# The first attention of a four-layer block, rewritten as one unrolled stage that shares a block with its feed-forward

### Which function is being tuned?

```python
x = x + tanh(g_xattn[0]) * L0_xattn(ctx, LN(x), mask)     # LN here has no gain; the next lines have one

def L0_xattn(x, latents, mask, ...):
    xn = layernorm(x, ln_x_g, ln_x_b)
    ln = layernorm(latents, ln_l_g, ln_l_b)
    q = ln @ W_q
    kv = concatenate([xn @ W_kv, ln @ W_kv], axis=1)
    k, v = (kv[..., :INNER], kv[..., INNER:])
    qn = rmsnorm(heads(q), q_gamma) * SCALE
    kn = rmsnorm(heads(k), k_gamma)
    sim = einsum('bhid,bhjd->bhij', qn, kn)
    sim = where(mask of the context, the latents all visible, sim, neg)
    out = einsum('bhij,bhjd->bhid', softmax(sim), heads(v))
    return out @ W_out + b_out
```

### What does the change do?

`latent_attention` computes the whole first attention as one stage, unrolled over the 16 blocks with a fixed lag of each operation, and stands in one block with the feed-forward and the second attention: `k.stages(a0, f0, ab1)`. `x` is also loaded transposed, and the tokens aren't normalised: the gain and the subtraction of the mean are folded into the weights (`centre`, `gained`), the product of the raw tokens is scaled by the token's root as it leaves PSUM (`put`), and a row from the bias is added. The two layer norms of the latents become one root of a combined variance. The norms of the queries go into the scale of the exponential, those of the keys into a multiplication on GpSimd, where the roots are taken too, for two blocks at a time (`norms`, `keys`). The mask comes in by a product of one row into PSUM ahead of the scores. The values are gathered transposed, so that one product by `W_out` for each head follows, and the sum of the exponentials divides as each head is added to `x`. The norm for the feed-forward follows two blocks at a time (`NormalisedTail`, which the other attentions use already). The diff, cut:

```diff
+            half = T // 2
+            sp.dma_start(k.mask0[:, :], d["mask0"]).then_inc(k.loaded["mask"], 16)
+            sp.dma_start(k.x[:, 0:half], d["x"][:, 0:half]).then_inc(k.loaded["x"], 16)
+            sp.dma_start(k.x[:, half:T], d["x"][:, half:T]).then_inc(k.loaded["second_x"], 16)
+            sp.dma_start(k.cols[:, :], d["cols"]).then_inc(k.loaded["first"], 16)
+            for n in ("wq0", "wkv0"):
+                sp.dma_start(k.w[n][:, :], d[n]).then_inc(k.loaded["first"], 16)
+            sp.dma_start(k.ctx_tok[:, 0:half], d["ctx"][:, 0:half]).then_inc(k.loaded["ctx"], 16)
+            sp.dma_start(k.ctx_tok[:, half:T], d["ctx"][:, half:T]).then_inc(k.loaded["second_ctx"], 16)
+            sp.dma_start(k.xnt[:, :], d["xt"]).then_inc(k.loaded["xt"], 16)
+            sp.dma_start(k.ctxt[:, :], d["ctxt"]).then_inc(k.loaded["ctxt"], 16)
+            sp.dma_start(k.rows[:, :], d["rows"]).then_inc(k.loaded["rows"], 16)
+            sp.dma_start(k.w["wo0"][:, :], d["wo0"]).then_inc(k.loaded["rows"], 16)
...
+def latent_attention(k):
...
+    after = NormalisedTail(k, a, S, lambda n: bank[6] if n < 6 else bank[4], 2)
+    STEPS = NB + 7
...
+    def slot(n):
+        n %= 9
+        return k.big[n // 3][:, n % 3 * 640:n % 3 * 640 + 640]
...
+    def tensor(pe):
+        def weights():
+            pe.wait_ge(S["gained"], 6)
+            pe.wait_ge(S["made"], 1)
+            pe.matmul(bank[0][:, 0:384], centre, gained[:, 0:384], start=True, stop=True)
+            pe.matmul(bank[1][:, 0:256], centre, gained[:, 384:640], start=True, stop=True).then_inc(S["centred"], 1)
+            for c, w in enumerate((wkv[:, P:2 * P], wq[:, :], wkv[:, 0:P])):
+                pe.matmul(bank[2][:, c * P:(c + 1) * P], shifts[:, 0, :], w, start=True, stop=True)
+            pe.matmul(bank[3][:, 0:256], shifts[:, 1, :], wkv[:, :], start=True, stop=True).then_inc(S["centred"], 1)
+        def project(n):
+            of = slice(n * P, (n + 1) * P)
+            if n == 0:
+                pe.wait_ge(k.loaded["xt"], 16)
+                pe.wait_ge(S["set"], 4)
+            else:
+                pe.wait_ge(S["put"], n)
+            pe.matmul(bank[n % 2][:, 0:384], k.xnt[:, of], own_w, start=True, stop=True)
+            if n == 0:
+                pe.wait_ge(k.loaded["ctxt"], 16)
+            pe.matmul(bank[2][:, 0:256], k.ctxt[:, of], other_w, start=True, stop=True).then_inc(S["proj"], 1)
+        def turn(n):
+            pe.wait_ge(S["key"], n + 1)
+            if n:
+                pe.wait_ge(S["tq"], n)
+            if n >= 3:
+                pe.wait_ge(S["half"], n - 2)
+            for to, at in enumerate((128, 384, 256)):
+                mm = pe.transpose(bank[3][:, to * P:(to + 1) * P], slot(n)[:, at:at + P], k.ident[:, :])
+            mm.then_inc(S["turn"], 1)
+        def score(n):
+            if n == 0:
+                pe.wait_ge(S["mask"], 2)
+                pe.wait_ge(S["made"], 4)
+            else:
+                pe.wait_ge(S["exp"], n)
+            for h in range(2):
+                pe.matmul(bank[4 + h][:, 0:256], k.pick[0:1, 0, :], mask[:, n, :, :].rearrange("p h c -> p (h c)"),
+                          start=True, stop=False)
+            pe.wait_ge(S["tq"], n + 1)
+            for h in range(2):
+                r = slice(64 * h, 64 * h + 64)
+                mm = pe.matmul(bank[4 + h][:, 0:256], qt[r, n % 2, :], kt[r, n % 2, :], start=False, stop=True)
+            mm.then_inc(S["score"], 1)
+        def turn_weights(n):
+            pe.wait_ge(S["exp"], n + 1)
+            if n:
+                pe.wait_ge(S["pt"], n)
+            if n >= 4 and n % 2 == 0 and (n - 4) // 2 < 6:
+                pe.wait_ge(S["kept"], (n - 4) // 2 + 1)
+            for c in range(4):
+                mm = pe.transpose(bank[6][:, c * P:(c + 1) * P], prob[:, n % 2, c * P:(c + 1) * P], k.ident[:, :])
+            mm.then_inc(S["pturn"], 1)
+        def gather(n):
+            pe.wait_ge(S["pt"], n + 1)
+            if n:
+                pe.wait_ge(S["added"], n)
+            for half, at in enumerate((512, 0)):
+                for h in range(2):
+                    mm = pe.matmul(bank[7][64 * h:64 * h + 64, 0:P], slot(n)[:, at + 64 * h:at + 64 * h + 64],
+                                   probt[:, n % 2, (2 * h + half) * P:(2 * h + half + 1) * P],
+                                   start=half == 0, stop=half == 1, skip_group_check=True)
+            mm.then_inc(S["pv"], 1)
+        def out(n):
+            pe.wait_ge(S["o"], n + 1)
+            pe.wait_ge(S["tq"], min(NB, n + 3))
+            if n == 0:
+                pe.wait_ge(S["fixed"], 1)
+            for h in range(2):
+                r, y = slice(64 * h, 64 * h + 64), (bank[3][:, 384:512], bank[7][:, P:2 * P])[h]
+                mm = pe.matmul(y, ot[r, n % 2, :], wo[r, :], start=True, stop=True)
+            mm.then_inc(S["out"], 1)
+        weights()
+        yield
+        for s in range(STEPS - 1):
+            if 0 <= s - 6 < NB:
+                out(s - 6)
+            if 0 <= s - 5 < NB:
+                turn_weights(s - 5)
+            if s < NB:
+                project(s)
+            if 0 <= s - 3 < NB:
+                turn(s - 3)
+            if 0 <= s - 5 < NB:
+                gather(s - 5)
+            if 0 <= s - 3 < NB:
+                score(s - 3)
+            if s >= 8 and s % 2 == 0:
+                pe.wait_ge(S["pt"], min(NB, s - 4))
+                after.turn(pe, (s - 8) // 2)
+        yield
+        after.turn(pe, NB // 2 - 1)
+    def scalar(act):
+        def weights():
+            act.wait_ge(k.loaded["first"], 48)
+            for at, w, gain in ((0, wkv[:, P:2 * P], "ln_l_g"), (P, wq[:, :], "ln_l_g"), (2 * P, wkv[:, 0:P], "ln_l_g"),
+                                (3 * P, wkv[:, :], "ln_x_g")):
+                act.activation(gained[:, at:at + w.shape[1]], w, ACT.Copy, scale=k.col(gain)).then_inc(S["gained"], 1)
...
+        def square(n):
+            act.wait_ge(S["put"], n + 1)
+            if n >= 2:
+                act.wait_ge(S["sum"], n - 1)
+            act.activation(sq[:, n % 2, :], slot(n)[:, 128:512], ACT.Square).then_inc(S["sq"], 1)
+        def exponential(n):
+            act.wait_ge(S["shift"], n + 1)
+            if n >= 2:
+                act.wait_ge(S["pturn"], n - 1)
+                act.wait_ge(S["inv"], n - 1)
+            for h in range(2):
+                ins = act.activation(prob[:, n % 2, 256 * h:256 * h + 256], bank[4 + h][:, 0:256], ACT.Exp,
+                                     scale=norm[:, 6 * n + h:6 * n + h + 1], bias=shift[:, n % 2, h:h + 1],
+                                     accum_out=rsum[:, n % 2, h:h + 1])
+            ins.then_inc(S["exp"], 1)
+        def keep_weights(n):
+            act.wait_ge(S["pturn"], n + 1)
+            if n >= 2:
+                act.wait_ge(S["pv"], n - 1)
+            act.activation(probt[:, n % 2, :], bank[6][:, :], ACT.Copy).then_inc(S["pt"], 1)
+        def keep_turned(n):
+            act.wait_ge(S["turn"], n + 1)
+            if n == 0:
+                act.wait_ge(S["fixed"], 1)
+            if n >= 2:
+                act.wait_ge(S["score"], n - 1)
+            act.activation(qt[:, n % 2, :], bank[3][:, 0:P], ACT.Copy, scale=k.col("q_gamma"))
+            act.activation(kt[:, n % 2, :], bank[3][:, P:3 * P], ACT.Copy).then_inc(S["tq"], 1)
+        def keep_gathered(n):
+            act.wait_ge(S["pv"], n + 1)
+            if n >= 2:
+                act.wait_ge(S["out"], n - 1)
+            act.activation(ot[:, n % 2, :], bank[7][:, 0:P], ACT.Copy).then_inc(S["o"], 1)
+        weights()
+        act.wait_ge(S["stats"], 7)
+        act.activation(std, var, ACT.Sqrt).then_inc(S["rooted"], 1)
+        act.wait_ge(k.loaded["rows"], 32)
+        act.activation(k.gate[:, :], k.rows[:, R_G:R_G + 8], ACT.Tanh).then_inc(S["gates"], 1)
+        yield
+        for s in range(STEPS - 1):
+            if s >= 9 and s % 2 == 1:
+                after.keep(act, (s - 9) // 2)
+            if 0 <= s - 1 < NB:
+                square(s - 1)
+            if 0 <= s - 4 < NB:
+                exponential(s - 4)
+            if 0 <= s - 5 < NB:
+                keep_weights(s - 5)
+            if 0 <= s - 3 < NB:
+                keep_turned(s - 3)
+            if 0 <= s - 5 < NB:
+                keep_gathered(s - 5)
+            if s >= 8 and s % 2 == 0:
+                after.scale(act, (s - 8) // 2)
+        yield
+        after.scale(act, NB // 2 - 1)
+        after.keep(act, NB // 2 - 1)
+    def vector(dve):
+        def roots():
+            for n in range(2 * NB):
+                if n % 8 == 0:
+                    dve.wait_ge(k.loaded[("x", "second_x", "ctx", "second_ctx")[n // 8]], 16)
+                src, b = (k.x, k.ctx_tok)[n // NB], n % NB
+                ins = dve.bn_stats(bn[:, n, :], src[:, b * P:(b + 1) * P])
+            link(ins)
...
+            dve.wait_ge(S["rooted"], 1)
+            link(dve.reciprocal(root, std))
...
+        def put(n):
```

(136 more changed lines are left out.)

581 lines of the change are left out of this document (131 added, 450 removed).

### What did one profiled run look like?

How to read it: one execution, slowest core, us unless ns; L and a number is a source line. 1 busy time by engine, 2 the same in 40 slices (tenths; PEclk the granted TensorE clock), 3 DMA queues, 4 the chain that set the end, 5 groups by cost and what they waited for, 6 DMA issues and landing times. The chain is left out here.

```text
span 1220.1 us, 24686 instructions
## 1 busy us (share of the span) xinstructions
PE 1116.6 (92%) x9741; PEld 835.1 (68%) x9757; DVE 767.4 (63%) x1577; ACT 711.3 (58%) x1303; POOL 410.7 (34%) x606
## 2 busy tenths in 40 slices
PE   1779799889999999999999889998969998999998
PEld 0568457878888888888887556664556764466667
DVE  5857656655565565566555149896468995745554
ACT  2569552156566666666666456777537877644440
POOL 0200001123323323443444353431464452644441
PEclk9979899999999999999999899999989999999999
DMA  4500000100000000000000000000000000033320
GB/s 178 207 1 1 1 1 1 71 1 1 1 2 1 2 1 1 2 2 2 1 1 2 1 1 2 2 2 2 1 1 2 2 2 1 5 89 101 91 85 19
DMA packets 13120, 27.09 MB, mean 22 GB/s; under 512 B 2608, under 2 KB 4944, under 8 KB 12112
## 3 DMA queue, kind: packets, MB, share of 16 engines
q1 hardware_dynamic: 13008, 25.54, 6.4%
HBM read 24.28 MB, written 1.25 MB: 21 GB/s over the span
## 5 line engine op out<-in xcount | busy, mean ns | idle before, releaser
L1294 POOL TENSOR_TENSOR work<-work 128x1024 f32<-128x1024 f32 x64 | 121.3, 1896 | 267.0 <-DVE work L1388 267.0
L1375 DVE TENSOR_REDUCE work<-psum 128x8 f32<-128x1024 f32 x64 | 78.0, 1219 | 86.5 <-PE psum L1174 86.5
L1316 ACT ACTIVATE work<-work 128x1024 f32<-128x1024 f32 x64 | 67.4, 1053 | 95.8 <-DVE work L1379 95.8
L1386 DVE TENSOR_REDUCE work<-work 128x8 f32<-128x1024 f32 x64 | 77.4, 1210 | 70.6 <-ACT work L1316 70.6
L1753 PEld LDWEIGHTS psum<-w_down,work 128*128 128x128 f32 x768 | 99.4, 191 | 28.8 <-issue 27.3
L1753 PE MATMUL psum<-w_down,work 128*128 128x128 f32 x768 | 100.6, 275 | 1.1 <-DVE x L1870 0.7
L1039 ACT ACTIVATE work<-psum 128x512 f32<-128x512 f32 x128 | 72.8, 596 | 46.2 <-PE psum L908 45.3
L1079 DVE TENSOR_REDUCE work<-psum 128x8 f32<-128x1024 f32 x64 | 75.2, 1217 | 22.0 <-PE psum L894 22.0
L908 PEld LDWEIGHTS psum<-ident,work 128*128 128x128 f32 x512 | 56.9, 142 | 44.4 <-ACT work L1036 21.8
L908 PE MATMUL psum<-ident,work 128*128 128x128 f32 x512 | 75.7, 281 | 7.5 <-ACT work L1039 5.9
L1379 DVE TENSOR_TENSOR work<-psum,work 128x1024 f32<-128x1024 f32 x64 | 78.4, 1225 | 6.4
(11 more groups left out here) (342 smaller groups left out, 2647.0 us busy)
## 6 DMA issues: line engine op xcount, KB each, us to landing
work<-chosen SPq DMA_DIRECT2D x80, 128.0 KB, 3.0
x<-in_x SPq DMA_DIRECT2D x1, 1024.0 KB, 4.8
ctx_tok<-in_ctx SPq DMA_DIRECT2D x1, 1024.0 KB, 6.8
ctxt<-in_ctxt SPq DMA_DIRECT2D x1, 1024.0 KB, 10.2
mask<-in_mask SPq DMA_DIRECT2D x1, 1024.0 KB, 7.1
w_down<-in_down SPq DMA_DIRECT2D x1, 1024.0 KB, 6.2
ctx_tok<-in_g SPq DMA_DIRECT2D x1, 1024.0 KB, 4.6
big<-in_u SPq DMA_DIRECT2D x1, 1024.0 KB, 7.4
```

The source lines that it names most:

```text
L1294: pool.tensor_tensor(prob[:, u % 2, h, :], prob[:, u % 2, h, :], rinv[:, u % 2, h].unsqueeze(2).broadcast_to([P, 8, P]), ALU.mult)\
L1316: act.activation(p, p, ACT.Exp).then_inc(S["exp"], 1)
L1375: dve.tensor_reduce(nmax[:, u % 2, h], s, AX.X, ALU.max, negate=True).then_inc(S["max"], 1)
L1386: dve.tensor_reduce(rsum[:, u % 2, h], prob[:, u % 2, h, :], AX.X, ALU.add).then_inc(S["sum"], 1)
```

### How fast was the old version?

| | us |
|---|---|
| median of 3 runs | 1222.13 (1221.99 to 1222.42) |
| the profiled execution, its own time | 1221.81 |
| its span | 1220.1 |
| TensorE busy | 1116.6 (92%) |
| VectorE busy | 767.4 (63%) |
| ScalarE busy | 711.3 (58%) |
| GpSimd busy | 410.7 (34%) |

### What was predicted before the run?

TensorE bounds the feed-forward, which waits for the attention: 20 + 15 + 70 + 9 us end that stage near 114 instead of 142.5; 28.5 + 2 = 30.5 saved, 1222 - 30.5 = 1191.5 us, range 1178 to 1206.

### What happened to the run time?

Faster: a run takes 1.7% less time than it did.

The changed kernel takes 1201.29 us (1199.11 to 1201.84, four runs) beside 1222.06 for the kernel before: 20.8 us less, a ratio of 0.9827 with a 95% interval of 0.9808 to 0.9845. The forecast was 1191.5 us, with a range of 1178 to 1206.

The account below looks back on a forecast made before the run.

Parts of the forecast that it names:

- whatever moves that start moves the end by as much: Feed-forward, bound by TensorE: its first product starts at 142.49 us, and the full 30.5 us saved passes to the end.
- The rounds: New attention stage: a loop through ScalarE, TensorE and VectorE, 4.35 us plus some 0.35, so 4.7 us; fifteen take 70.
- signals: Within each round of the new attention stage: some 0.35 us for signals between engines, on top of 4.35 us.
- Setup: Start of the new attention stage: 20 us of loads, statistics and roots.
- Fill: New attention stage, before the first exponential: 15 us while the pipeline fills.
- Ending: New attention stage: 9 us from the last exponential's start down to the transposed tokens for the feed-forward.
- The hand-over: From attention to feed-forward: some 2 us saved, as first routing products and projections stand ahead of the stage's end.
- The strongest rival: New stage's gaps keep TensorE's clock near half speed: stage ends near 152 us, time about 1230; chance of slower 0.04.

### Why the forecast held in direction, and which of its terms were off

The forecast was 30.5 us less, and 20.8 less were measured, 1.7%. It gave 0.94 to faster and 0.02 to the same; if changes within 2% are called the same, those chances were far too sure.

**What made the kernel faster.** The forecast said that the feed-forward starts only when the whole first attention is done, and that whatever moves that start moves the end by as much. This held, but for 0.9 us. Layer norms, projections and attention were five stages behind barriers and ended at 142.2 us; as one stage they ended at 122.5, and the feed-forward's long run of products came 23.6 us earlier, of which the span kept 22.7. The main cause is the merging inside the attention: two passes over the 16 blocks, 37.1 us for projections and 59.0 for attention, became one of fifteen rounds of 4.68 us, 70.1 us, and an ending of 14.0, and the norms (11.8, 14.1 and 8.5 us) became a setup and some small operations in the rounds. It is not the shared block with the feed-forward: with the attention put in a block of its own the kernel took 1201.49 us, beside 1201.29. In the trace of that run the feed-forward's long run started 9.9 us behind the last store instead of 3.9, and 3.8 us later in all, of which 1.5 were left at the end of the span and none in the median. How much of the gain is the merging of the passes, and how much the folding of the norms into the weights, no run separates.

**The rounds: right in size, half right in reason, and so in part by luck.** A round was forecast at 4.7 us, as a loop from the exponential over ScalarE's copies, TensorE's scores and VectorE's maximum back to it, 4.35 us of work and 0.35 for signals. It measured 4.68. One round in the changed kernel's timeline, and the start of the next:

```profile
66.03 0.56 ACT L521 ACTIVATE work<-psum,work 128x256 f32<-128x256 f32 x1 [1.25 <-DVE work L650]
...
67.13 0.59 ACT L530 ACTIVATE work<-psum 128x512 f32<-128x512 f32 x1
67.77 0.66 PE L457 MATMUL psum<-work,big 128*64 128x128 f32 x8 [0.57 <-ACT work L530]
67.85 0.40 ACT L539 ACTIVATE work<-psum 128x256 f32<-128x256 f32 x1
68.36 0.39 PE L433 MATMUL psum<-negb,pick 1*128 1x256 bf16 x2
68.68 0.70 PE L438 MATMUL psum<-work 64*128 64x256 f32 x4
...
69.42 0.69 DVE L646 TENSOR_REDUCE work<-psum 128x2 f32<-128x512 f32 x1 [0.76 <-PE psum L438]
70.22 0.16 DVE L650 TENSOR_TENSOR work<-work 128x2 f32<-128x2 f32 x1
70.34 0.52 ACT L513 ACTIVATE work<-big 128x384 f32<-128x384 f32 x1
70.75 0.56 ACT L521 ACTIVATE work<-psum,work 128x256 f32<-128x256 f32 x1
...
71.66 1.19 POOL L711 TENSOR_TENSOR big<-big,work 128x256 f32<-128x256 f32 x2
...
72.33 0.55 PE L423 MATMUL psum<-ident,big 128*128 128x128 f32 x3
```

The loop is there, but in this round two things stand in it that the forecast did not have. TensorE reaches the scores behind the gather of another block and the product of the mask (67.77 to 68.68), not behind ScalarE's copy, which had ended at 68.25. And the shift was ready at 70.38, while the exponential began at 70.75, since ScalarE squares a later block first (70.34). These parts happen to weigh as much as what they replace: the gather and the mask 0.9 us where the forecast had 0.75 for two copies, the squaring 0.37 where it had 0.35 for signals, for which it showed no row; and the two exponentials fill 1.10 us (66.03 to 67.13) where it had 1.35. In the next round the copies wait for a turned block, which TensorE turns only when GpSimd has scaled the keys (71.66 to 72.33). With the columns of the maximum halved, 0.27 us off the loop, the round shown stayed at 4.72 us and the next fell from 4.71 to 4.44, and so on in turn, about 0.14 us a round. With the power on GpSimd, 2.1 us, taken out, pairs of rounds lost 0.2 to 0.3 us, in the same one of the two. So no one wait sets the pace: ScalarE's order in one round, and the chain of keys, scores and maximum in the other, end within 0.3 us of each other. TensorE is not idle behind them either, with 8.9 of the 10 us from 70 to 80 busy.

**Setup: a step that failed.** 20 us were forecast for loads, statistics and roots, up to the first block, with no row behind the figure; it was 24. Nothing in the forecast stands for the fact that GpSimd's fills run beside VectorE in the new stage. VectorE's first operation took 3.54 us beside a fill of 3.50, and the cast behind it 2.21 us, where it took 0.69 in the kernel before. With the fills moved ahead of the stage the first block left PSUM 3.2 us earlier. The kernel took 1197.74 us, 3.6 less, but in that trace the stage ended 1.4 us later than in the changed kernel, at a granted clock of 0.50, so the 3.2 us are shown in the setup and not at the end. The Trainium skill has this rule in "SBUF — State Buffer", section "Who interferes with whom": VectorE's copies, casts and tensor_scalar in a mode with two ports share a pair of SBUF ports with GpSimd, and whichever starts first holds it for its whole instruction. By that rule the fill, 0.04 us ahead, blocks the operation up to its own end, and the trace agrees: 10.66 us for the one and 10.58 for the other.

**Fill: close by luck.** 15 us were forecast, with no working shown, and 14.3 measured. But TensorE's products took twice as long there (1.65 us for the 384 columns of a projection at 25 us, 0.81 from 42 us on), so that a block came every 3.6 us. How long that lasts differs between executions: with the attention in a block of its own a projection took 0.91 at 36.45 us already, and the second exponential came at 40.99 us instead of 42.81. With idle products on TensorE closing one gap of 0.95 us the product behind it fell from 1.62 to 0.81 us, and after 4.63 us of standing still it was 1.65 again. The Trainium skill describes such a gate in "TensorE: Matmul & The Clock Gate", section "What's actually happening", with two levels of 1.2 and 2.4 GHz, the lower one after idling, and these durations agree with it.

**Ending: the largest miss.** 9 us were forecast from the last exponential's start to the stored tokens, and it was 14.0. The forecast gave no working for its 9 us. The steps are in program order, and the last block's turned weights wait behind the output product of the block before (111.23), its own output product behind the turning of an earlier pair (114.84 to 115.18), and the last scaling on ScalarE stands behind the feed-forward's first activations (the second of them starts at 120.20, the scaling at 120.70), though its root was ready at 119.69. The root on GpSimd is 2.6 us of the ending (117.09 to 119.69). With the attention in a block of its own, without those activations, the ending took 13.3 us.

**The hand-over** was worth 3.9 us, where 2 were forecast: the feed-forward's long run starts 3.9 us behind the last store, and 7.8 before.

**What the sum missed at the end.** Up to the hand-over the terms close: of the 30.5 us forecast, 4.0 went in the setup and 5.0 in the ending, 0.7 came back in the fill and 1.9 at the hand-over, which leaves 24 beside the 23.6 measured. The forecast passed on its whole gain. In the traces it is 23.6 us at the hand-over and 22.7 at the end, and the median is 2.2 us above the profiled execution. The mean granted clock was 0.984 in that execution and 0.969 to 0.970 in the other three. About half of that difference may be no difference in speed: the 0.984 counts 1.00 between 20 and 40 us, where the products took their long form, and a run with the same products there reads 0.65 and 0.50 in these stretches, 8.5 us of clock or 0.007 of the mean by this estimate. The likely reason for the rest is the ending, where no more blocks are projected and TensorE has less to do: it was at the full clock up to about 115 us in the profiled execution, but in three of the variants (fills moved, idle products in the setup, power left out) the clock fell to 0.50 between 90 and 100 us, and the ending then took 17 us instead of 14. An idle product in each of the last six steps gave a median of 1198.57 us, 2.7 less, with mean clocks of 0.974 to 0.989, but with a ratio whose interval overlaps the change's, and its clock still fell for some microseconds. No trace of a slower execution of the unedited change is at hand, so this stays likely and not shown.

**The strongest rival** in the forecast was a clock near half speed through the whole stage, with a time of 1230 us. In the changed kernel TensorE ran at its lower level in the setup and while the pipeline filled, by the length of its products, and for a short time near the end of the stage; between 42 and 95 us the granted clock was 1.00. In the slowest of the variants (idle products in the setup) the clock was at 0.50 from 100 to beyond 120 us, and that kernel took 1204.52 us, not 1230.

### What carries over to other kernels?

When several passes over the same blocks become one pipeline, price the round as the longest way around through the engines in program order, and price setup and ending apart: here the rounds came out within 1%, though partly by luck, and setup and ending, 9 us too low together, were the error. The ending of a deep pipeline is not one block's latency, since every engine still steps through the other blocks' work in its fixed order. Look for GpSimd's fills beside VectorE at a stage's start: moved into an idle time they let the first block through 3.2 us earlier. And before a few microseconds are put down to an edit, compare the two traces at a point behind it: here the traces of two kernels drifted 3.0 us apart behind 350 us, in stages that no edit touched and where the granted clock differed.

### What did the runs show of the hardware?

- A row of 4096 bfloat16 zeros on one partition took GpSimd 3.50 us, the same bytes as 2048 float32 words 1.79 us, and 2048 bfloat16 zeros on each of 128 partitions 1.88.
- A VectorE operation on 128 columns that began 0.04 us behind a fill of GpSimd ended 0.08 us behind that fill's end, once with a fill of 3.50 us and once with one of 0.95.
- A power of 12 numbers per partition took GpSimd 2.29 us and of 2 numbers 0.71, other small operations 0.20 to 0.29.
- The granted clock of the stretches is not to be trusted near the start: it reads 1.00 from 10 to 40 us in the changed kernel, where products of 384 columns took 1.65 us, and 0.50 from 30 to 40 us in the run with idle products in the last steps, where the same products took the same 1.65.
- Six idle products on TensorE in the ending, which only add work, did not lengthen the kernel: 1198.57 us beside 1201.29, with overlapping intervals of the ratios. Whether they shorten it is not shown.
